# Attention tiles of a gated cross-attention block: transposed by DMA instead of on TensorE, with the projections reordered

**Profile.** One profiled execution on the slowest core, in us unless ns is written; L12 is line 12 of the kernel. 1 busy time (PEld: TensorE's weight loads), 2 busy tenths in 40 slices (PEclk: granted clock), 3 DMA queues, 4 the chain that ended last, 5 costly groups with the idle time before them and its releaser, 6 DMA issues.

```text
span 637.4 us, 12429 instructions
## 1 busy us (share of the span) xinstructions
PE 588.9 (92%) x4756; PEld 292.5 (46%) x4756; DVE 485.0 (76%) x1028; ACT 397.1 (62%) x614; POOL 418.7 (66%) x345
## 2 busy tenths in 40 slices
PE   2769899999999999999999999999999999999894
PEld 1324545445454544445454544545454444545451
DVE  5987687868687877868777786868788784858485
ACT  3746775675847566684847567584756668282751
POOL 4553839576684938668593957668493966557674
PEclk9898999999999999999999999999999999999998
DMA  8967231835447281835437192654629153412114
GB/s 301 264 163 190 83 66 35 249 58 196 86 139 152 59 240 34 222 80 188 101 87 203 34 252 46 212 78 143 139 68 240 34 166 60 148 18 91 60 34 165
DMA packets 128490, 82.60 MB, mean 130 GB/s; under 512 B 119088, under 2 KB 119600, under 8 KB 122544
## 3 DMA queue, kind: packets, MB, share of 16 engines
q1 hardware_dynamic: 128432, 81.81, 48.7%
HBM read 38.80 MB, written 16.78 MB: 87 GB/s over the span
## 4 chain that ended last, share of the span: by engine, by line
PE 32%; DVE 26%; ACT 26%; issue 9%; POOL 4%; DMA 2%; SPq 1%; DVEq 0%; ACTq 0%; POOLq 0%
PE ps_proj L346 23%; ACT p L657 9%; ACT pT_hi L659 8%; DVE res L883 5%; ACT qT_hi L641 4%; DVE nmax L845 3%; DVE res L852 3%; PE ps_tr L440 3%; POOL res L1145 3%; DVE pT_lo L828 3%; PE ps_score L379 2%; ACT ps_tr L677 2%; DVE qT_lo L840 2%; DVE a L868 2%; DVE attT_lo L899 2%
## 5 line engine op out<-in xcount | busy, mean ns | idle before, releaser
L346 PE MATMUL ps_proj<-xnT,wq_hi 128*128 128x512 f16 x512 | 155.1, 385 | 3.7 <-DMA xnT<-xn_hilo 3.7
L1134 POOL TENSOR_TENSOR pT_lo<-p,pT_hi 128x1024 f16<-128x1024 f32 x48 | 101.6, 2131 | 54.9 <-ACT pT_hi L659 54.9
L622 ACT ACTIVATE attT_hi<-ps_tr 128x512 f16<-128x512 f32 x64 | 38.0, 597 | 128.1 <-PE ps_tr L440 128.1
L1123 POOL TENSOR_TENSOR xn_hilo<-xn,xn_hilo 128x512 f16<-128x512 f32 x64 | 76.2, 1201 | 50.0 <-ACT xn_hilo L622 50.0
L346 PE MATMUL ps_proj<-wo_hi,attT_hi 128*128 128x512 f16 x256 | 97.5, 381 | 6.1 <-DVE attT_lo L899 6.1
L346 PE MATMUL ps_proj<-xnT,wq_lo 128*128 128x512 f16 x256 | 98.0, 383 | 0.0
L346 PE MATMUL ps_proj<-wo_lo,attT_hi 128*128 128x512 f16 x256 | 97.0, 379 | 0.0
L346 PE MATMUL ps_proj<-wo_hi,attT_lo 128*128 128x512 f16 x256 | 97.0, 379 | 0.0
L840 DVE SCALAR_TENSOR_TENSOR qT_lo<-ps_proj,bqk,qT_hi 128x512 f16<-128x512 f32 x64 | 48.0, 749 | 54.6 <-ACT qT_hi L641 54.6
L1145 POOL TENSOR_TENSOR res<-res,bias_b 128x512 f32<-128x512 f32 x64 | 79.5, 1272 | 11.9 <-DVE pT_lo L828 10.8
L1141 POOL TENSOR_TENSOR res<-res,bo_b 128x512 f32<-128x512 f32 x64 | 80.5, 1290 | 0.0
(11 more groups left out here) (118 smaller groups left out, 1189.2 us busy)
## 6 DMA issues: line engine op xcount, KB each, us to landing
res<-in_x SPq DMA_DIRECT2D x16, 1024.0 KB, 6.1
x_in<-in_x SPq DMA_DIRECT2D x15, 1024.0 KB, 7.1
out_x<-res SPq DMA_DIRECT2D x15, 1024.0 KB, 4.8
x_in<-in_x SPq DMA_DIRECT2D x2, 512.0 KB, 4.7
y<-in_L_xattn_Wq SPq DMA_DIRECT2D x1, 1024.0 KB, 8.0
pT_hi<-in_L_ffn_ternary_weight SPq DMA_DIRECT2D x1, 1024.0 KB, 6.3
att<-in_L_xattn_Wo SPq DMA_DIRECT2D x1, 1024.0 KB, 8.2
yqT<-yq SPq DMA_TRANSPOSE x33, 3.0
```

The lines of the kernel that those rows point to most:

```text
L346: last = pe.matmul(dst, lhsT, rhs, start=k0 and n == 0, stop=k1 and n == len(pairs) - 1)
L1123: gp.tensor_tensor(xn_hilo[:, t, 1, :], xn[:, t % 2, :], xn_hilo[:, t, 0, :], ALU.subtract).then_inc(xn_split, 1)
L1134: gp.tensor_tensor(pT_lo[:, 2 * c:2 * c + 2, :].rearrange("p a n -> p (a n)"), p32[:, c % 2, :], pT_hi[:, 2 * c:2 * c + 2, :].rearrange("p ...
```

**Timings so far.**

- median of 3 runs: 640.35 us (638.58 to 640.88)
- the profiled execution: 639.16 us, span 637.4 us
- TensorE busy, granted clock: 588.9 us (92%), 0.989
- VectorE / ScalarE / GpSimd busy: 76% / 62% / 66%
- DMA queue of the kernel: 48.7% of 16 engines, 81.81 MB

**Computes.**

```python
# x (8, 1024, 512) f32; context (8, 64, 256); 16 heads of 32
h = layernorm(x)
q = h @ Wq + bq;  k = ctx @ Wk + bk;  v = ctx @ Wv + bv
att = concat_heads(softmax(q_h @ k_h.T / sqrt(32)) @ v_h)
x = x + tanh(g_xattn) * (att @ Wo + bo)
x_int = clip(round(layernorm(x) / act_scale), -127, 127)
x = x + tanh(g_ffn) * ((x_int * act_scale) @ (ternary_weight - 1).T + bias)
```

**Change tried.** In groups 0 to 14 each attention tile is split into high and low f16 rows in SBUF (ScalarE rounds, VectorE subtracts), and one DMA transpose for each tile brings both parts to `attT`. Group 15 still uses TensorE. In a step the first q chunk now comes before the output projections; these and the feed-forward matmuls take other PSUM banks, and the lists of ScalarE, VectorE and GpSimd are reordered. Cut to the core:

```diff
-        attT_hi = sb("attT_hi", [P, C, GT], F16)
-        attT_lo = sb("attT_lo", [P, C, GT], F16)
+        att_hilo = sb("att_hilo", [P, T, 2, D], F16)
+        attT = sb("attT", [P, T, 2, C, P], F16)
...
         def ffn_bank(g, t):
             if g == G0:
                 return score_bank(t)
-            return y_bank(g, t) if g == G1 and t >= 2 else ps_proj[:, t % 2, :]
+            if g == G1:
+                return y_bank(g, t) if t >= 2 else ps_proj[:, (t + 1) % 2, :]
+            return ps_proj[:, t - 1, :] if t in (1, 2) else ps_tr[:, 1, :]
+
+        def attention_bank(t):
+            return ps_proj[:, (t + 1) % 2, :]
...
+            def transpose_att(s):                      # SyncE
+                for t in range(T):
+                    sp.wait_ge(att_split, T * s + t + 1)
+                    sp.dma_start(attT[:, t, :, :, :].rearrange("p h c n -> p (h c) n"),
+                                 att_hilo[:, t, :, :].rearrange("p h d -> p (h d)"),
+                                 transpose=True).then_inc(attT_landed[t], 16)
...
                     for n in range(2):
                         transpose_yq(s - 1, n)
+                transpose_att(s)
+                if has(s - 1):
                     sp.wait_ge(out_ready, T * s)
                     sp.dma_start(out_g[s - 1], res[:, 1 - slot, :, :]).then_inc(out_stored[1 - slot], 16)
...
             def step(s, b, slot, bank):                # TensorE
-                for t in range(T):
-                    if has(s - 1):
-                        project_out(s - 1, s, t)
-                    if has(s):
-                        if t == 0:
-                            score_for_max(s, b, slot, 0)
-                    if t == 0 and has(s - 1):
-                        transpose_att(s - 1, 2)
-                    if t < T - 1 and has(s):
-                        score_for_max(s, b, slot, t + 1)
-                    if t == 0 and has(s - 1):
-                        transpose_att(s - 1, 3)
-                if has(s + 1):
-                    project_q(s + 1, s, 1 - slot, 0, range(0, C // 2))
-                if has(s):
-                    transpose_max(s)
-                if has(s + 1):
-                    project_q(s + 1, s, 1 - slot, 0, range(C // 2, C))
+                first, second = range(0, C // 2), range(C // 2, C)
+                score_for_max(s, b, slot, 0)
+                project_q(s + 1, s, 1 - slot, 0)
+                score_for_max(s, b, slot, 1)
+                project_out(s - 1, s, 0)
+                score_for_max(s, b, slot, 2)
+                project_out(s - 1, s, 1)
+                score_for_max(s, b, slot, 3)
+                project_out(s - 1, s, 2)
+                project_out(s - 1, s, 3, first)
+                transpose_max(s)
+                project_out(s - 1, s, 3, second)
                 for n in range(2):
                     score(s, b, slot, 2 * n)
                     score(s, b, slot, 2 * n + 1)
                     project_q(s + 1, s, 1 - slot, n + 1)
                 project_q(s + 1, s, 1 - slot, C - 1)
                 for t in range(T):
-                    if has(s - 1):
-                        feed_forward(s - 1, s, t)
-                    if has(s):
-                        apply_v(s, b, bank, t)
-                    if has(s) and t >= 2:
-                        transpose_att(s, t - 2)
+                    feed_forward(s - 1, s, t)
+                    apply_v(s, b, bank, t)
...
+            def high_att(s, t):                        # ScalarE, all four at the end of its step
+                if has(s - 1):
+                    act.wait_ge(attT_landed[t], 16 * s)
+                act.wait_ge(att_ready, T * s + t + 1)
+                copy(att_hilo[:, t, 0, :], att[:, t, :]).then_inc(att_hi_ready, 1)
...
+            def low_att(s, t):                         # VectorE
+                dve.wait_ge(att_hi_ready, T * s + t + 1)
+                V.tensor_tensor(att_hilo[:, t, 1, :], att[:, t, :], att_hilo[:, t, 0, :],
+                                ALU.subtract).then_inc(att_split, 1)
...
                 low_qT(s + 1, 3)                       # VectorE, end of its step
-                for t in range(T):
-                    add_ffn(s - 1, 1 - slot, t)
-                    if t == 1 and has(s + 3):
-                        shift1(s + 3, 1 - slot)
-                    divide(s, t)
-                    if t >= 2:
-                        low_attT(s, t - 2)
+                divide(s, 0)
+                add_ffn(s - 1, 1 - slot, 0)
+                divide(s, 1)
+                low_att(s, 0)
+                add_ffn(s - 1, 1 - slot, 1)
+                low_att(s, 1)
+                divide(s, 2)
+                add_ffn(s - 1, 1 - slot, 2)
+                low_att(s, 2)
+                divide(s, 3)
+                if has(s + 3):
+                    shift1(s + 3, 1 - slot)
+                add_ffn(s - 1, 1 - slot, 3)
+                low_att(s, 3)
```

More of the change, by code:

```diff
@@ L161, in build @@
         bv_hi, bv_lo = (p32[:, 1, i:i + 256].bitcast(F16).rearrange("p (k n) -> p k n", k=C) for i in (0, 256))
-        ctxT_hi = attT_hi[:, 0:CI, :]
-        ctxT_lo = attT_hi[:, CI:C, :]
-        wk_hi, wk_lo = attT_lo[:, 0:2, :], attT_lo[:, 2:4, :]
+        ctxT_hi, ctxT_lo, wk_hi, wk_lo = (attT[:, t, :, :, :].rearrange("p h c n -> p h (c n)") for t in range(T))
         wv_hi, wv_lo = yq[:, 0:2, :].bitcast(F16), yq[:, 2:4, :].bitcast(F16)
@@ L205, in build @@
             sem(n) for n in ("att_transposed", "attT_hi_ready", "attT_ready"))
+        att_hi_ready, att_split = sem("att_hi_ready"), sem("att_split")
+        attT_landed = [sem(f"attT_landed{t}") for t in range(T)]
         res_biased, wo_done, x1_ready = sem("res_biased"), sem("wo_done"), sem("x1_ready")
@@ L351, in project_q @@
                     pass
+                elif has(s - 1) and c == 0:
+                    if has(s - 2):
+                        pe.wait_ge(out_ready, T * (s - 2) + 2)
+                    else:
+                        pe.wait_ge(qT_ready, C * s + 3)
+                elif has(s - 1) and c < C - 1:
+                    pe.wait_ge(x1_ready, T * (s - 1) + c + 2)
                 elif c >= 2:
                     pe.wait_ge(qT_ready, C * g + c - 1)
-                elif has(s - 1):
-                    pe.wait_ge(x1_ready, T * (s - 1) + c + 3)
                 elif has(g - 1):
@@ L384, in transpose_max @@
             def transpose_max(s):
-                if has(s - 1):
-                    pe.wait_ge(attT_ready, T * (s - 1) + 3)
+                if has(s - 2):
+                    pe.wait_ge(y_rounded, T * (s - 1))
+                elif has(s - 1):
+                    pe.wait_ge(wt_ready, 1)
                 pe.wait_ge(max_ready, T * (s + 1))
@@ L430, in transpose_att @@
                 if t >= 2:
-                    pe.wait_ge(attT_ready, T * s + t - 1)
+                    pe.wait_ge(attT_ready, t - 1)
                 else:
                     pe.wait_ge(maxT_ready, s + 1)
[L434 to L437, removed]
+                    pe.wait_ge(out_ready, T * G0)
                 pe.wait_ge(att_ready, T * s + t + 1)
@@ L445, in project_out @@
                     pe.wait_ge(x1_ready, T * g + t - 1)
-                pe.wait_ge(attT_ready, T * g + t + 1)
-                ts = slice(t * P, (t + 1) * P)
+                elif g == G1:
+                    pe.wait_ge(x1_ready, T * G0 + t + 3)
+                elif t == 1 and has(g + 2):
+                    pe.wait_ge(qT_ready, C * (g + 2) + 1)
+                elif has(g - 1):
+                    pe.wait_ge(out_ready, T * (g - 1) + 3)
+                else:
+                    pe.wait_ge(qT_ready, C + 4)
+                if g == G1:
+                    pe.wait_ge(attT_ready, t + 1)
+                else:
+                    pe.wait_ge(attT_landed[t], 16 * (g + 1))
                 for k in ks:
-                    last = split_mm(ps_proj[:, t % 2, :],
-                                    ((attT_hi[:, k, ts], wo_hi[:, k, :]), (attT_hi[:, k, ts], wo_lo[:, k, :]),
-                                     (attT_lo[:, k, ts], wo_hi[:, k, :])), k == 0, k == C - 1)
+                    last = split_mm(attention_bank(t),
+                                    ((attT[:, t, 0, k, :], wo_hi[:, k, :]), (attT[:, t, 0, k, :], wo_lo[:, k, :]),
+                                     (attT[:, t, 1, k, :], wo_hi[:, k, :])), k == 0, k == C - 1)
                 if ks[-1] == C - 1:
@@ L460, in feed_forward @@
                     pe.wait_ge(x1_ready, T * g + t + 3)
-                elif t >= 2:
-                    pe.wait_ge(out_ready, T * g + t - 1)
+                elif t == 0:
+                    pe.wait_ge(y_rounded, T * g + 3)
+                elif t == T - 1:
+                    pe.wait_ge(out_ready, T * g + 1)
                 else:
-                    pe.wait_ge(qT_ready, C * (s + 1) + t + 3)
+                    pe.wait_ge(qT_ready, C * (s + 1) + t + 2)
                 if g == G1 and t == T - 1:
@@ L579, in _ @@
```

(107 more changed lines are left out.)

**Effect.** New time over old: 1.0297, so slower.

The kernel after takes 658.33 us (median of 4, 657.67 to 659.55) against 639.47 us on the same chip: 1.0297 times as long, 95% interval 1.0272 to 1.0323. It is 3% slower, where 616 us was forecast.

The account below looks back on a forecast made before the run. The prediction took TensorE, busy 92%, to bound the loop: 35.4 us of transposes removed, less about 10 us of new waits, leaves 25 us, so 640 - 25 = 615 us. It forecast 616 us, 605 to 635 in 8 of 10 cases.

Parts of the forecast that it names:

- a subtraction that I sized at 0.69 us: End of a step on VectorE: each of four attention-tile subtractions was taken to last 0.69 us.
- VectorE's total stays alike: VectorE over the kernel: its total work was to stay alike, since each tile still takes one subtraction.
- The end of the step: Before the last divides, four subtractions instead of two: TensorE waits 0.5 to 1 us a step, about 10 us in all.
- the sum: Whole kernel: 35.4 us of transposes leave TensorE, about 10 us is lost to waits, 25 us stay.
- the longest wait: TensorE's matmuls in the loop: longest repeating wait, for the low part of the transposed attention, 0.4 us a step.
- Its slack holds: Feed-forward input: it starts one projection later, and its slack was expected to hold that; no size given for the slack.
- the 35 us off TensorE: TensorE in groups 0 to 14: four transposes a tile removed, 2.36 us a step, 35.4 us over 60 tiles.
- The 12 us of the queue: DMA queue in a step: four tile transposes at 3.0 us each, with room on engines busy 50.8%.
- my strongest way to a slower kernel: Transposes queue behind each other and 1 MB loads; waits of 3.5 us a step, about 654 us; slower given 0.11.

**Why the prediction was wrong.**

**The main cause of the loss: a subtraction that I sized at 0.69 us takes 1.18 us.** The prediction said that VectorE's total stays alike, since each attention tile still takes one subtraction. That step failed: VectorE got 53.2 us more work, 29 us of it here. The old subtraction read its f32 operand from PSUM (0.68 us); the new one has both operands in SBUF and runs while GpSimd adds biases, and takes 1.18 us, while GpSimd's additions go from 1.27 to 1.49 us. In the group that comes before the loop it took 1.29 us beside GpSimd and 0.69 us after GpSimd had stopped. Four of them add 2.0 us a step at the end of VectorE's list, which the next step's first matmuls wait for. With that one operand read from PSUM, order and all else as changed, the kernel took 637.4 us instead of 658.3 us, 1.0009 times the kernel before instead of 1.0297: the whole loss. In steps at a granted clock of 1.00 the one operand is worth 1.8 us (37.59 against 35.76 us).

The Trainium skill states it in "GPSIMD Engine Reference", section "8. Key points": GpSimd shares its SBUF interfaces with VectorE and contends with VectorE instructions that have two SBUF inputs. The trace agrees: 1.18 against 0.68 us. It does not for every pair: in the kernel before, GpSimd's power operation ran beside the subtraction of the last probabilities, which has two SBUF operands, and both kept their times (1.02 and 1.22 us; the last section has the rows).

**The end of the step was the right place, with the wrong size.** I expected TensorE to wait there 0.5 to 1 us a step because of four subtractions instead of two, before the last divides; in the change's order two of them stand before the third divide, which the next step waits for, and three before the last. It waits 20.0 us in 11 steps for the divide and 6.4 us for the row maximum, 2.4 us a step; with the subtraction at 0.68 us, 4.4 us in 11 steps, 0.4 us a step. So the order by itself costs less there than I had allowed.

**The second wait was not in the sum.** The value matmuls wait 1.9 us a step for the low part of the last probabilities. They waited 0.3 us for it before the change too, so this chain had no slack to give, and I looked only at the longest wait. One part of the 1.9 us is the same contention: its subtraction went from 1.215 to 1.935 us beside GpSimd's clip, because both now come at the same time. With that subtraction also read from PSUM the wait fell to 1.2 us a step. Moving GpSimd's power operation away from it did nothing (662.9 us), and only the clip then ran beside it, so the clip is the partner. The rest comes with the new order: with the last probabilities taken ahead of the layer norm the wait was gone.

**"Its slack holds" failed.** I let the feed-forward's input come one q projection later without reading its slack. With the last probabilities taken ahead of the layer norm, and the tile's subtraction reading PSUM, the feed-forward waited 2.0 us a step for its transposed input and 1.1 us for a rounding, and the time stayed at 637.4 us. About 1.1 us of this lateness is that run's own, since it puts a subtraction ahead of the rounding. In the change's own order, with both contended subtractions read from PSUM, the feed-forward waited 11.9 us in 11 steps, in 5 of 12 steps enough to make them 36.3 instead of 35.0 us, and the kernel took 628.5 us, 0.986 of before. So there is a second limit close to the old one, and in none of these kernels did more than 10 us of the 35 us off TensorE stay. How much of the layer norm's lateness is order and how much contention stays open: its scaling of two columns went from 0.56 to 0.91 us on average, and no run took that back.

**What held.** The transposes cost TensorE about what I said (31.2 us less busy, 35.4 us forecast), a transpose by DMA lands in 3.0 us, and no matmul in the loop waited for one. The 12 us of the queue that I counted for a step's four transposes were times to landing, not work of the queue: its busy share went from 50.8% to 66.3%, by my estimate some 6 us of a step (66.3% of 37.6 us against 50.8% of 36.4 us). With a small DMA in place of each transpose the kernel took 659.9 us, so my strongest way to a slower kernel, transposes that queue, was not what happened; that its 654 us lies near the measured 658.3 us is chance.

**What to carry to other kernels.**

When an operand moves from PSUM to SBUF, size the VectorE operation by one with two SBUF operands in the same stretch, and look at what GpSimd does at that moment; here one such operand was worth 3% of the kernel. When work leaves the engine that sets the pace, list each other chain of the step with its slack before counting the gain: here the last probabilities had none (TensorE already waited 0.3 us a step for them), and the layer norm too little. And a reorder can bring operations of two engines side by side that never met before, so lengths taken from the old trace hold only for the old neighbours.

**What the runs showed of the hardware.**

The contention works both ways and unevenly. Beside the tile's subtraction a GpSimd addition became 17% longer on average (1.27 to 1.49 us) and the subtraction 73% (0.68 to 1.18 us); the clip kept its 1.04 us while the subtraction beside it got 0.72 us longer; the 4-column power operation went from 1.02 to 1.98 us beside the subtraction of the last probabilities, and back to 1.02 us where that read PSUM. To run side by side is not enough, though. Kernel before, VectorE and GpSimd:

```profile
321.44 1.22 DVE L828 TENSOR_TENSOR pT_lo<-p,pT_hi 128x1024 f16<-128x1024 f32 x1
321.09 1.02 POOL L1114 TENSOR_TENSOR rstd<-ve,half 128x4 f32<-128x4 f32 x1
```

Here the power operation started 0.35 us ahead of the subtraction, and neither became longer. In the kernel after it started 0.83 us behind it (328.99 against 328.16 us) and took 1.98 us. No run tests whether the order of their starts decides.

With the tile's subtraction reading PSUM, TensorE's clock fell in 9 of 12 steps. Stretches of 1 us of that kernel (us, busy of PE, PEld, DVE, ACT, POOL, then granted clock, DMA share, GB/s):

```profile
288.00:289.00 1.00, 0.00 (x0) 0.00 (x0) 1.00 (x2) 0.00 (x0) 1.00 (x1) 1.00 0.01 3
289.00:290.00 1.00, 0.96 (x26) 0.88 (x27) 1.00 (x2) 0.00 (x0) 1.00 (x2) 1.00 1.09 210
290.00:291.00 1.00, 1.00 (x7) 0.49 (x6) 0.97 (x4) 0.00 (x0) 1.00 (x2) 0.71 0.26 50
291.00:292.00 1.00, 1.00 (x23) 1.00 (x21) 0.68 (x1) 0.63 (x1) 1.00 (x1) 0.50 0.00 0
...
293.00:294.00 1.00, 1.00 (x8) 0.45 (x7) 1.00 (x3) 0.53 (x1) 1.00 (x2) 0.58 0.00 0
```

TensorE had idled 1.9 us for the probabilities, and after it had resumed the clock went to 0.50, the 1.2 GHz level, for some 3 us. One step later the same idle time left it at 1.00, as it did in the loop of the kernel after; what makes the difference stays open. That kernel's 10 executions ran at 0.965 to 0.978 and took 642.9 to 636.0 us, longer at the lower clock, and its steps 35.76 us at 1.00 and 36.7 to 37.4 us where it fell, so part of what the mended subtraction gave was taken back there.
